# A two-order cross network with gathered embeddings: start-up order of loads and stores, and the last tile's MLP, rearranged

### What is the reference?

```python
e = stack([tbl_f[ids[:, f]] for f in range(39)], axis=1)        # (1024, 39, 16)
x0 = xk = e
for W in (f0, f1, f2):                                          # each layer has 128 outputs
    g = xk.shape[1]
    z = einsum('bfd,bgd->bfgd', x0, xk).reshape(b, 39 * g, 16)
    cur = einsum('bpd,pm->bmd', z, W)
    outs.append(cur)
    xk = cur
z = sum(concatenate(outs, axis=1), axis=-1)                     # (1024, 384)
h = concatenate([z, dense_ctx], axis=1)                         # (1024, 400)
h = maximum(h @ W_top1 + b_top1, 0)                             # 512 wide
h = maximum(h @ W_top2 + b_top2, 0)                             # 256 wide
y = h @ W_top3                                                  # (1024, 1)
```

### What was edited?

- ScalarE casts all three parts of `w1` before it stores chunk 0 (one part before it until now); it then issues three of the seven pair loads of chunk 0 itself, and takes layer 1's output of chunk 0 (`take_high(0)`) ahead of the store of chunk 1 instead of behind it. The store of chunk 2 moves from slot 5 to slot 9.
- VectorE multiplies chunk 1's pair tiles in slots 2 to 8 (0 to 6 until now), and chunk 2's in slots 13 to 24 (6 to 18 until now).
- `w2` is loaded after the loads of chunk 2, and the MLP's weights after those of chunk 3; both were right behind chunk 0's.
- For the last tile, the products of `ctxt` and `sum1` with `W_top1` are made between the second and the third Gram product of the last chunk, in ring banks, and only those with `sum2` and `sum3` are left for later.
- `ctxt` and its weights have 128 rows with zeros in rows 16 to 127; `ctxt` is loaded in slot 40 of the tile itself. The last MLP layer gives a column of 128 outputs instead of a row, stored as 128 elements of 4 bytes.

```diff
--- before.py
+++ after.py
@@ -45,13 +45,14 @@
 
 STORE_AT = 16
 SPREAD_AT = 12
-SECOND_STORE_AT = 5
+SECOND_STORE_AT = 9
+CTX_AT = 40
 MULT_AT = (6, 8, 10, 12, 14, 16, 18)
 L1_AT = (0, 2, 4, 6, 8, 10, 12)
 HIGH_AT = 14
 LOW_AT = 15
-FIRST_MULT_AT = (0, 1, 2, 3, 4, 5, 6)
-FIRST_L1_AT = (4, 5, 7, 9, 11, 13, 14)
+FIRST_MULT_AT = ((2, 3, 4, 5, 6, 7, 8), (13, 15, 17, 19, 20, 22, 24))
+FIRST_L1_AT = (5, 7, 8, 9, 11, 13, 14)
 FIRST_HIGH_AT = 16
 FIRST_LOW_AT = 17
 DIAG_AT = (3, 4, 6, 8)
@@ -80,6 +81,16 @@
     return FIRST_L1_AT if g == 0 else L1_AT
 
 
+def mults_at(g, u):
+
+    early = [(n + 1, at.index(SLOTS * g + u)) for n, at in enumerate(FIRST_MULT_AT)
+             if SLOTS * g + u in at]
+    n = g + 2
+    if len(FIRST_MULT_AT) < n < ALL and u in MULT_AT:
+        early.append((n, MULT_AT.index(u)))
+    return early
+
+
 def column(f):
 
     return GATHERS * (f % 4) + f // 4
@@ -112,7 +123,9 @@
             order += [("y", SLOTS * g + u, i) for i in range(2)]
             if g > 0 and u in gram_at(g % CHUNKS):
                 order.append(("gram", g - 1, gram_at(g % CHUNKS).index(u)))
-    return order + [("gram", ALL - 1, s) for s in range(UNITS)]
+    order += [("gram", ALL - 1, s) for s in range(2)]
+    order += [("h1", m) for m in range(HID1 // P)]
+    return order + [("gram", ALL - 1, s) for s in range(2, UNITS)]
 
 
 def build(nc, t_ids, t_first, t_table, t_ctx, t_wu, t_wl, t_w1, t_w2, t_top1, t_b1, t_top2, t_b2, t_top3,
@@ -134,7 +147,7 @@
         wl = sb("wl", [P, FIELDS * P], F32R)
         w2 = sb("w2", [P, FIELDS, P])
         top1 = sb("top1", [P, 3, HID1])
-        top1c = sb("top1c", [CTX, HID1])
+        top1c = sb("top1c", [P, HID1])
         top2 = sb("top2", [P, HID1 // P, HID2])
         top3 = sb("top3", [P, HID2 // P])
         b1 = sb("b1", [P, HID1 // P])
@@ -162,10 +175,10 @@
         sum1 = sb("sum1", [P, P])
         sum2 = sb("sum2", [P, P])
         sum3 = sb("sum3", [P, P])
-        ctxt = sb("ctxt", [CTX, P])
+        ctxt = sb("ctxt", [P, P])
         h1 = sb("h1", [P, HID1 // P, P])
         h2 = sb("h2", [P, HID2 // P, P])
-        y = sb("y", [1, P])
+        y = sb("y", [P, 1])
 
         ps_ring = [bank(f"ps_ring{i}") for i in range(RING)]
         ps_l1 = bank("ps_l1")
@@ -192,6 +205,7 @@
         s_wh = sem("s_wh")
         s_wl = sem("s_wl")
         s_ones = sem("s_ones")
+        s_zeros = sem("s_zeros")
         s_z1 = sem("s_z1")
         s_l1 = sem("s_l1")
         s_x1h = sem("s_x1h")
@@ -232,6 +246,11 @@
 
             return s_emb[n % AHEAD], LAND * GATHERS * (n // AHEAD + 1)
 
+        def pair_of(n, i):
+
+            start = x0_dram[n % CHUNKS, DELTAS * i, 0:1]
+            return bass.AP(start.tensor, start.offset, [[N, FIELDS], [N, DELTAS], [1, N]])
+
         def x0t_there(n):
             return s_x0t[n % 3], LAND * (n // 3 + 1)
 
@@ -253,22 +272,19 @@
                 return s_prod, act_banks(q, k) - 1 + what[2]
             return s_acc, dve_ops(q, k) - 1 + what[2]
 
-        out_t = t_out.rearrange("(t p) o -> t o p", p=P)
+        out_t = t_out.rearrange("(t p) o -> t p o", p=P)
 
         @block.sync
         def _(sp):
-            def load_rows(n):
+            def load_rows(n, pairs_of):
                 c = n % CHUNKS
                 sp.wait_ge(*stored(n))
                 wait(sp, s_z1, PAIRS * (n - 1))
                 rows = x0_dram[c, 0:FIELDS, None, :].broadcast_to([FIELDS, DELTAS, N])
                 sp.dma_start(same[:, n % 2, :], rows).then_inc(s_same[n % 2], LAND)
-                for i in range(PAIRS):
+                for i in pairs_of:
                     wait(sp, s_l1, PAIRS * (n - 1) + i + 1)
-                    first = x0_dram[c, DELTAS * i, 0:1]
-                    rows = bass.AP(first.tensor, first.offset,
-                                   [[N, FIELDS], [N, DELTAS], [1, N]])
-                    sp.dma_start(pairs[:, i, :], rows).then_inc(s_pair[i], LAND)
+                    sp.dma_start(pairs[:, i, :], pair_of(n, i)).then_inc(s_pair[i], LAND)
 
             def load_x0t(n):
 
@@ -290,17 +306,21 @@
                          t_wl.rearrange("p i m -> p (i m)")).then_inc(s_w0, LAND)
             for i in range(W1_PARTS):
                 sp.dma_start(gram[:, w1_part(i), :], t_w1[:, w1_part(i), :]).then_inc(s_w1[i], LAND)
-            load_rows(0)
+            load_rows(0, range(0, PAIRS, 2))
             load_x0t(0)
-            sp.dma_start(w2[:, :, :], t_w2).then_inc(s_w2, LAND)
-            for dst, src in ((top1[:, :, :], t_top1[0:3 * P, :].rearrange("(k p) n -> p k n", p=P)),
-                             (top1c[:, :], t_top1[3 * P:3 * P + CTX, :]),
-                             (top2[:, :, :], t_top2.rearrange("(k p) n -> p k n", p=P)),
-                             (top3[:, :], t_top3), (b1[:, :], t_b1), (b2[:, :], t_b2)):
-                sp.dma_start(dst, src).then_inc(s_top, LAND)
             for n in range(1, ALL):
-                load_rows(n)
+                load_rows(n, range(PAIRS))
                 load_x0t(n)
+                if n == 2:
+                    sp.dma_start(w2[:, :, :], t_w2).then_inc(s_w2, LAND)
+                if n == 3:
+                    sp.wait_ge(s_zeros, 1)
+                    for dst, src in ((top1[:, :, :],
+                                      t_top1[0:3 * P, :].rearrange("(k p) n -> p k n", p=P)),
+                                     (top1c[0:CTX, :], t_top1[3 * P:3 * P + CTX, :]),
+                                     (top2[:, :, :], t_top2.rearrange("(k p) n -> p k n", p=P)),
+                                     (top3[:, :], t_top3), (b1[:, :], t_b1), (b2[:, :], t_b2)):
+                        sp.dma_start(dst, src).then_inc(s_top, LAND)
 
         @block.gpsimd
         def _(pool):
@@ -439,11 +459,54 @@
                     if m == HID2 // P - 1:
                         mm.then_inc(s_h2_ps, 1)
                 if ut == Y_AT:
-                    pe.wait_ge(s_h2, t)
-                    for n in range(HID2 // P):
-                        mm = nc.tensor.matmul(ps_mlp[0:1, 0:P], top3[:, n:n + 1], h2[:, n, :],
-                                              start=(n == 0), stop=(n == HID2 // P - 1))
-                    mm.then_inc(s_y_ps, 1)
+                    last_layer(t)
+
+            def last_layer(t):
+                pe.wait_ge(s_h2, t)
+                for n in range(HID2 // P):
+                    mm = nc.tensor.matmul(ps_mlp[:, 0:1], h2[:, n, :], top3[:, n:n + 1],
+                                          start=(n == 0), stop=(n == HID2 // P - 1))
+                mm.then_inc(s_y_ps, 1)
+
+            def first_of_h1(m):
+
+                cols = slice(P * m, P * m + P)
+                emptied("h1", m)
+                if m == 0:
+                    pe.wait_ge(s_ctx, LAND * TILES)
+                    pe.wait_ge(s_sum1, TILES)
+                nc.tensor.matmul(ring("h1", m)[:, 0:P], top1c[:, cols], ctxt[:, :],
+                                 start=True, stop=False)
+                nc.tensor.matmul(ring("h1", m)[:, 0:P], top1[:, 0, cols], sum1[:, :],
+                                 start=False, stop=False)
+
+            def more_of_h1(m, k, x):
+                cols = slice(P * m, P * m + P)
+                return nc.tensor.matmul(ring("h1", m)[:, 0:P], top1[:, k, cols], x[:, :],
+                                        start=False, stop=(k == 2))
+
+            def last_tail():
+                t = TILES
+                for m in range(HID1 // P):
+                    first_of_h1(m)
+                for s in range(2, UNITS):
+                    gram_of(ALL - 1, s)
+                pe.wait_ge(s_gram, UNITS * ALL)
+                pe.wait_ge(s_yo, t - 1)
+                for f in range(FIELDS):
+                    mm = nc.tensor.matmul(ps_mlp[:, 0:P], w2[:, f, :], gram[:, column(f), :],
+                                          start=(f == 0), stop=(f == FIELDS - 1))
+                mm.then_inc(s_l3, 1)
+                pe.wait_ge(s_sum2, t)
+                for m in range(HID1 // P):
+                    more_of_h1(m, 1, sum2)
+                pe.wait_ge(s_sum3, t)
+                for m in range(HID1 // P):
+                    mm = more_of_h1(m, 2, sum3)
+                mm.then_inc(s_h1_ps, 1)
+                for ut in range(H2_AT[0], H2_AT[-1] + 1):
+                    tail(t, ut)
+                last_layer(t)
 
             pe.wait_ge(s_masks, LAND * 2)
             pe.wait_ge(*stored(0))
@@ -466,10 +529,9 @@
                             pe.wait_ge(s_w2, LAND)
                             pe.wait_ge(s_top, LAND * 6)
                         tail(t, SLOTS * c + u)
-            for s in range(UNITS):
+            for s in range(2):
                 gram_of(ALL - 1, s)
-            for ut in range(TSLOTS):
-                tail(TILES, ut)
+            last_tail()
 
         @block.scalar
         def _(act):
@@ -542,9 +604,6 @@
                                ).then_inc(s_gram, 1)
 
             def tail(t, ut):
-                if ut == 5:
```

(30 more changed lines are left out.)

### What does the profiler show before the change?

The page is one execution under the profiler, slowest core; times in us unless marked ns, Lnnn a source line. Parts: engine busy times, 40 slices in busy tenths (PEclk is TensorE's granted clock), DMA queues, the critical chain, the costliest instruction groups (busy, mean ns, idle before and its releaser), DMA issues.

```text
span 1337.9 us, 19711 instructions
## 1 busy us (share of the span) xinstructions
PE 1286.0 (96%) x5616; PEld 977.9 (73%) x5616; DVE 1034.7 (77%) x3246; ACT 755.5 (56%) x2572; POOL 989.7 (74%) x708
## 2 busy tenths in 40 slices
PE   3699999999999999999999999999999999999997
PEld 2466777877777777777778777787777777777786
DVE  3599888678886888768886788867888588876781
ACT  1355666456654666556665566655665556654672
POOL 6689888768886788858886688876888668753561
PEclk9899999999999999999999999999999999999998
DMA  6732222122222232222222222212222122221000
GB/s 179 209 81 55 62 69 62 53 47 64 67 55 57 50 65 66 55 49 62 65 63 51 51 62 63 67 45 55 62 62 62 55 52 62 61 60 42 1 1 1
DMA packets 179312, 81.90 MB, mean 61 GB/s; under 512 B 138498, under 2 KB 148106, under 8 KB 179076
## 3 DMA queue, kind: packets, MB, share of 16 engines
q1 hardware_dynamic: 102132, 71.52, 20.1%
q10 hardware_dynamic: 66832, 6.57, 3.7%
q0 software_dynamic: 10240, 2.58, 2.0%
HBM read 74.12 MB, written 6.49 MB: 60 GB/s over the span
## 4 chain that ended last, share of the span: by engine, by line
PE 84%; DVE 10%; issue 2%; POOL 2%; DMA 1%; ACT 0%; ACTq 0%; SPq 0%; POOLq 0%; DVEq 0%
PE ps_ring L392 57%; PE ps_l L368 13%; DVE acc L654 7%; PE ps_mlp L412 5%; PE ps_ring L401 4%; PE ps_mlp L428 3%; POOL emb L312 2%; PE ps_mlp L437 1%; DVE pairs L620 1%; DVE x1l L626 1%; DVE sum_next L631 1%; DMA x_dram<-emb 1%; ACTq L483 0%; DMA emb<-in_table,rows_of 0%; PE ps_mlp L444 0%
## 5 line engine op out<-in xcount | busy, mean ns | idle before, releaser
L654 DVE SCALAR_TENSOR_TENSOR acc<-ps_ring,x0t,acc 128x128 f32<-128x128 f32 x2816 | 770.4, 341 | 196.1 <-PE ps_ring L392 195.0
L518 ACT ACTIVATE prod<-ps_ring,x0t 128x128 f32<-128x128 f32 x2048 | 558.1, 384 | 488.0 <-PE ps_ring L392 487.2
L333 POOL TENSOR_TENSOR prod<-prod 128x1024 f32<-128x1024 f32 x192 | 460.0, 2396 | 241.8 <-ACT prod L518 240.1
L392 PE MATMUL ps_ring<-wh,x1h 128*128 128x512 f32 (+1 forms) x1280 | 599.7, 469 | 21.1 <-DVE acc L654 12.1
L392 PE MATMUL ps_ring<-wl,x1h 128*128 128x512 f32 (+1 forms) x1280 | 500.7, 391 | 0.0
L392 PE MATMUL ps_ring<-wh,x1l 128*128 128x512 f32 (+1 forms) x1280 | 498.4, 389 | 0.0
L312 POOL DMA_INDIRECT emb<-in_table,rows_of x320 | 329.2, 1029 | 66.8 <-issue 38.7
L392 PEld LDWEIGHTS ps_ring<-wh,x1h 128*128 128x128 f32 x1280 | 241.8, 189 | 116.9 <-issue 34.7
L392 PEld LDWEIGHTS ps_ring<-wl,x1h 128*128 128x128 f32 x1280 | 242.4, 189 | 77.0 <-issue 34.4
L392 PEld LDWEIGHTS ps_ring<-wh,x1l 128*128 128x128 f32 x1280 | 241.4, 189 | 52.1
L368 PE MATMUL ps_l<-pairs,ws 117*128 117x512 f32 x448 | 229.1, 593 | 0.6 <-DVE pairs L620 0.6
(11 more groups left out here) (31 smaller groups left out, 296.2 us busy)
## 6 DMA issues: line engine op xcount, KB each, us to landing
pairs<-x_dram SPq DMA_DIRECT2D x224, 234.0 KB
same<-x_dram SPq DMA_DIRECT2D x32, 234.0 KB
emb<-in_table,rows_of POOLq DMA_INDIRECT x320, 2.6
xt_dram<-spread ACTq DMA_DIRECT2D x32, 80.0 KB
x0t<-xt_dram SPq DMA_DIRECT2D x32, 80.0 KB, 3.1
gram<-in_w SPq DMA_DIRECT2D x3, 832.0 KB, 7.9
w<-in_w SPq DMA_DIRECT2D x1, 2496.0 KB, 12.9
x_dram<-emb ACTq DMA_DIRECT2D x32, 72.0 KB, 2.8
```

The lines of the kernel that those rows point to most:

```text
L333: nc.gpsimd.tensor_tensor(part[:, :, 0:wide], part[:, :, 0:wide], part[:, :, a * wide:(a + 1) * wide], ALU.add).then_inc(s_fold, 1)
L392: mm = nc.tensor.matmul(out, x[:, g % 2, P * s:P * s + P], w[:, cols], start=(m == 0), stop=(m == 2))
L518: ins = nc.scalar.mul(prod[:, q % 2, i, P * at:P * at + P], ring("y", j, i)[:, P * n:P * n + P], x0t[:, g % 3, f % 4, 2 * h + i, f // 4:f ...
L654: nc.vector.scalar_tensor_tensor(to, src, x0, to, ALU.mult, ALU.add).then_inc(s_acc, 1)
```

### What were the times without the change?

| what | value |
|---|---|
| time, median of 3 runs | 1341.41 us (1340.89 to 1343.24) |
| time of the profiled execution | 1340.54 us |
| span in the trace | 1337.9 us |
| PE (TensorE matmul) busy | 1286.0 us, 96% of the span |
| DVE (VectorE) busy | 1034.7 us, 77% |
| ACT (ScalarE) busy | 755.5 us, 56% |
| POOL (GpSimd) busy | 989.7 us, 74% |
| mean granted TensorE clock | 0.992 of full |
| chain that ended last | PE 84%, DVE 10%, issue 2%, POOL 2%, DMA 1% |
| POOL, L312, indirect gather, x320 | mean 1029 ns |
| POOL, L333, add of 128x1024, x192 | mean 2396 ns |
| DMA, mean over the span | 61 GB/s |

### What was expected?

TensorE was taken to set the pace from about 90 to 1305 us, so time won before layer 2 is kept; start -11 us and end -3.5 us make -14.5 us: 1327 us, range 1321 to 1333.

### What happened to the run time?

New time over old: 0.9837, so faster.

The changed kernel takes 1320.79 us (median, 1317.66 to 1321.08) against 1341.97 us of the kernel before in the same comparison (1340.89 to 1343.24): ratio 0.9837, 95% interval 0.9819 to 0.9854. The profiled execution took 1320.58 us with a span of 1318.8 us, 19.1 us less than before.

A forecast was written before the change was run, and what follows sets the result against it.

The forecast's parts named there:

- a term that the prediction set to zero: Context of the MLP: its zero rows cost nothing that the prediction could see.
- The start: Before layer 2's steady run: earlier copy, earlier chunk 1 pairs and two queues, limited by GpSimd, sum to -11 us.
- GpSimd's pace: Chunk 0: 20 gathers at 1.03 us and six adds at 2.40 us can't begin earlier, which limits the start's gain.
- The first step: Chunk 0: with layer 1's copy ahead of the store and the weights gone, layer 2 starts some 9 us earlier.
- The second queue for chunk 0's pairs: Chunk 0's pair loads: two queues give perhaps 1 us.
- The end: Last tile: moved passes, hidden copy and clock, against a store cost, sum to -3.5 us.
- products moved into the wait and a hidden copy: Last tile: half of 32 passes move into the Gram wait, -2.6 us; the `sum2` part hides `sum3`'s copy, 0.3 us.
- The clock: After the last Gram wait: work in it may keep TensorE's clock up, worth up to 2.5 us, 1 counted.
- the output's store: End of the kernel: storing 4-byte elements may cost 0.5 us.
- The way to a slower kernel that the prediction feared: SyncE's queue: moved weights delay chunks 3 and 4's pair loads some 10 us each; 1346 us, chance of slower 0.03.

### Why the time fell by more than was forecast

**The main cause is a term that the prediction set to zero.** It said that the zero rows under the context cost nothing, and looked no further. They gave more than half of the whole gain: with nothing changed but the context and its weights padded from 16 to 128 rows, the kernel before went from 1341.51 to 1328.76 us. With 64 rows it stayed at 1341.47 us. TensorE loses 0.37 us each time a product on 16 or 64 rows stands between products on 128. The kernel had 32 such places, four in each of eight tiles. 32 x 0.37 = 11.8 us, and the trace of the kernel with 128 rows shows 10.7 us in seven tiles and 1.35 us in the last. The Trainium skill, "TensorEngine Tiling (Array Packing)", section "Key Properties", says that changing the tiling mode, not just the tile, drains TensorE, and its list of modes has heights of 32, 64 and 128 rows. The trace agrees: the loss came at 16 and at 64 rows in the same size, and was gone at 128. That the product on 16 rows runs in another of these modes, and that the 0.37 us are such a drain, is a reading; no run here shows it directly.

The prediction could have read this off the trace of before. There, eight MLP passes on 128 rows took 0.81 us from their first start to that of the layer 2 pass behind them, and eight of which the last two are on 16 rows took 1.18 us. The means of one pass of the same line (321 ns with 16 rows, 274 with 128) pointed the same way. What hid it is that the loss is not idle time: it counts as busy, with no releaser.

**The start was put at 11 us and gave 6.** (The terms listed for it add up to 12 to 14 us; 11 is what GpSimd's pace was to leave of them.) The first step was right. ScalarE's copy of chunk 0's layer 1 no longer waits behind a store, layer 2 starts at 37.65 us and not 44.76 (7.1 us; 9 were forecast), chunk 1's pairs are there at 44.12 us and not 52.07, and the lead grew to 14.4 us by the end of chunk 0. The missed part came after that: the forecast took GpSimd's pace as a cap on the lead, and had no wait by which a lead once won is given back. In the profiled execution ScalarE reached the next store that has to wait for gathers, that of chunk 3, at about 69 us; the gathers landed at 70.38, one piece of the store took 3.71 us to issue beside the load of `w2`, and TensorE idled 4.54 us for the products and the copy behind that store. A further 2.1 us went in chunk 1.

That is one way of two. With only the start changed (1334.43 us against 1341.51) and with the row output put back, `w2` was issued together with that store and not 3 us ahead of it, the piece took 0.98 and 0.68 us, and the wait of 4.54 us was not there. TensorE waited for VectorE in chunk 0 instead (3.48 us in one trace; 2.79 and 1.22 us in the other), where a product of a pair tile took 3.13 and 2.46 us beside an add of GpSimd, and 0.67 to 0.74 us clear of one. The lead at chunk 5 was 4.8 and 7.7 us in those two traces. With the store of chunk 3 three slots later and the copy ahead of it, one execution kept a lead of 14.4 us into chunk 5 and took 1313.1 us, but two of four did not come below 1319; and with the store in its old place and only the start changed, one of four came to 1328.0 us. So what decides from one execution to the next how much of the lead is kept stays open.

The second queue for chunk 0's pairs was put at 1 us. From SyncE's first load to the last of the seven products it took 10.6 us, and 11.7 before (11.2 in the two padded kernels, which load on one queue): 0.6 to 1.1 us. It does not show in the time of the last product (34.11 us and 33.92 before), because the gathers of chunk 0 landed later in this execution and its store was issued at 20.19 us and not 18.86.

**The end was put at 3.5 us and gave 0.8, out of two errors that nearly cancel.** Up to the last copy of `y` the new order saves 6.9 us, and not 3.9. The MLP products of the last step fell from 5.54 us, the copy ahead of them included, to 1.80 us; 1.35 us of these 3.7 were the change of rows again, and the rest is near the 2.9 us that had been counted for products moved into the wait and a hidden copy. The clock gave 2.7 us between these two traces, where 1 had been counted: layer 3 took 8.97 us and not 11.69, at the full 2.4 GHz from its first pass. With the last tile put back in the old order, and the clock at 0.62 of full in the first stretch of layer 3, the part from the Gram products to the copy of `y` took 4.9 us longer, 2.5 of them in the Gram and layer 3 passes. In five traces without work in the wait layer 3 took 10.35 to 11.83 us; in three with it, 8.97 twice and 10.60 once, where the clock fell in spite of the work. So this gain is neither of one size nor a sure one. Against it stands the output's store. Written as 128 elements of 4 bytes it took 7.1 us to land and the span ended 7.6 us behind the last copy; as one element of 512 bytes it ended 1.5 us behind it. That is 6.1 us, where 0.5 had been set. With the row output back, everything else as changed, the kernel took 1315.48 us. The Trainium skill, "DMA: Bandwidth & Descriptors", section "Specifications", gives 512 bytes as the least transfer for line rate, below which the DMA engine reads, modifies and writes. The trace agrees that the form below 512 bytes is the slow one; no run here shows by which mechanism.

**The column output has a small gain too**, which the prediction did not count: its matmuls are 0.32 us a tile cheaper, 2.2 us in seven tiles. The way to a slower kernel that the prediction feared, pair loads of chunks 3 and 4 held up by the weights, did not come about for chunk 3: `w2` took 11.0 us to land, from 67.2 us on, and the pair loads were issued from 81.0 us, after it. The load of `w2` cost time in another place, at the issue of the store of chunk 3.

**The sum.** By the two traces: start 6.0, seven tiles 12.3, the last tile's order, clock and rows 6.9, the store -6.1: 19.1 us of span (the medians differ by 21.2). Of the 12.3, the rows make 10.7 and the column's matmuls 2.2, less 0.5 us lost once between chunks 11 and 12 in this trace alone. The forecast of 14.5 us was short because of the 12 us in the steady part; the two terms it did have, 11 and 3.5, were both too large as net amounts (6.0 and 0.8).

### What carries over to other kernels?

A small product on fewer rows than its neighbours costs more than its passes: compare the starts of the passes around it with those around a full one, since the loss counts as busy and has no releaser, and fill the rows up with zeros where memory allows (to 128, as 64 gave nothing). In an engine that runs in order, moving one wait out of the way can bring the next one forward: follow the engine's list to the next item that waits for another engine before counting the gain, and look at what a load that is moved will then stand beside. A store that ends the kernel is on the path whole, so its element size matters even for 512 bytes in all.

### What did the hardware show that was not expected?

- A product on 16 or on 64 rows between products on 128 rows costs 0.37 us (1.18 and 1.17 us a group, against 0.81 us with 128 rows), at full clock. The size is the same for both.
- Issuing one piece of a store to DRAM took ScalarE's queue 3.6 to 4.3 us where the load of `w2` (2496 KB) had been issued 3 to 5 us ahead of it, and 0.68 and 0.98 us where it was issued together with it.
- A product of VectorE on 117x512 took 0.67 to 0.74 us clear of GpSimd's adds, and up to 3.23 us beside one.
- 128 elements of 4 bytes took 7.1 us to land on otherwise idle queues (the median of six stores in the middle of the run was 8.1 us); one element of 512 bytes let the span end 1.5 us after the copy.
- The start is not the same from one execution to the next: at the copy of chunk 5 the traces of the kernel before, of the one with 128 rows and of the one with 64 rows, which share their start but for two memsets of VectorE and a wait on them, stood at 0, +0.4 and +3.6 us.
